# Reordering the head, storing each tile whole, and giving three rows of the late tiles to GpSimd

## The diff under test

- Head: the loads of gate_one and of the first columns of wide_sb move from SyncE's queue to the start of ScalarE's. VectorE computes the first group's total before it starts on the cells of tile 3, and the cells of tile 3 are cut in other pieces, the last one behind VectorE's own seed. Some of TensorE's filler products become shorter or go, and the last 9-row chunk of tile 0 is finished within tile 0.
- Stores: in tiles 18 to 22 the last 7-row chunk was evicted in one ScalarE operation with its two halves of the partitions crossed, and put right by two small stores beside a large one. It is now evicted in two operations, as elsewhere, and each of these tiles is stored whole.
- Rows: in tiles 19 to 23, rows 0 to 2 are computed by GpSimd, in SBUF alone: four products, the bias, and three additions into the output, eight operations of 3 rows. ScalarE's seed and VectorE's taps start at row 3 there, and the edge column at row 3 too. The store of such a tile also waits for these rows.

```diff
--- before.py
+++ after.py
@@ -47,6 +47,7 @@
 TAIL = TILES - AHEAD - 1
 DIAGS = 3
 EARLY_DIAG = TAIL + 1
+POOL_ROWS = 3
 LAST = NGROUP - 1
 QUARTER = HW // 4
 GATE_HALF = QUARTER // 2
@@ -103,21 +104,20 @@
 S_END = S_ABOVE + C
 
 
-def crossed(k, c):
-    return TAIL <= k < TILES - 1 and c == S_CHUNKS - 1
-
-
 def stores(k):
-    return 3 if k == 0 or crossed(k, S_CHUNKS - 1) else 1
+    return 3 if k == 0 else 1
 
 
 def landed(k):
     return 16 * sum(stores(j) for j in range(k % OUT_BUFS, k, OUT_BUFS))
 
 
+def top_d(k):
+    return POOL_ROWS if k > TAIL else 0
+
+
 def evictions(k, c):
-    return (sum(1 if crossed(j, i) else 2 for j in range(k) for i in range(S_CHUNKS))
-            + sum(1 if crossed(k, i) else 2 for i in range(c)))
+    return 2 * (S_CHUNKS * k + c)
 
 
 def b_rows(c):
@@ -167,6 +167,7 @@
         coef = sb("coef", [P, 2, PER, TAPS])
         diag = sb("diag", [P, DIAGS, TAPS, HALF])
         edges = sb("edges", [P, 2, 2, H])
+        shares = sb("shares", [P, TAPS - 1, POOL_ROWS * W])
         expo = sb("expo", [P, 1])
         rs_chan = sb("rs_chan", [C, 1])
         rs_gate = sb("rs_gate", [P, 1])
@@ -329,6 +330,9 @@
         tap2_done = sem("tap2_done")
         d_out = sem("d_out")
         edge_begun = sem("edge_begun")
+        shares_done = sem("shares_done")
+        pool_rows_sum = sem("pool_rows_sum")
+        pool_rows_out = sem("pool_rows_out")
         edge_out = sem("edge_out")
 
         block = ctx.enter_context(nc.Block())
@@ -336,9 +340,6 @@
 
         @block.sync
         def _(sp):
-            sp.dma_start(gate_one[:, :], early.rearrange("(q j t) e -> q j (t e)", j=1, t=PER).broadcast_to(
-                [QUAD, GROUP, PER * E_END])).then_inc(gate_one_in, 16)
-            sp.dma_start(wide_sb[:, 0:W_BIAS], wide[:, 0:W_BIAS]).then_inc(ident_in, 16)
             for t in range(PER):
                 sp.dma_start(image0[:, t, :], x_image0[t]).then_inc(image0_in[t], 16)
 
@@ -349,12 +350,6 @@
             def store(k, first=0, end=H):
                 sp.dma_start(out_tiles[k // PER, k % PER][:, first * W:end * W],
                              xout[:, k % OUT_BUFS, first * W:end * W]).then_inc(stored[k % OUT_BUFS], 16)
-
-            def store_crossed(k, first, end):
-
-                for own, other in (HALVES, HALVES[::-1]):
-                    sp.dma_start(out_tiles[k // PER, k % PER][own, first * W:end * W],
-                                 xout[other, k % OUT_BUFS, first * W:end * W]).then_inc(stored[k % OUT_BUFS], 16)
 
             load(0).then_inc(loaded[0], 16)
             load(1).then_inc(loaded[1], 16)
@@ -374,12 +369,10 @@
                 if k + IN_BUFS < TILES:
                     load(k + IN_BUFS).then_inc(loaded[k % IN_BUFS], 16)
                 sp.wait_ge(d_out, k + 1)
+                if top_d(k) > 0:
+                    sp.wait_ge(pool_rows_out, k - TAIL)
                 sp.wait_ge(s_out, evictions(k, S_CHUNKS))
-                if crossed(k, S_CHUNKS - 1):
-                    first, end = s_rows(S_CHUNKS - 1)
-                    store(k, 0, first)
-                    store_crossed(k, first, end)
-                elif k == 0:
+                if k == 0:
                     store(k, 0, TOP_B)
                     store(k, b_rows(2)[0], H)
                 else:
@@ -440,6 +434,42 @@
                 eng.tensor_tensor(diag[:, k % DIAGS, :, :], eye.rearrange("p (a f) -> p a f", a=1).broadcast_to([P, TAPS, HALF]),
                                   each.broadcast_to([P, TAPS, HALF]), ALU.mult).then_inc(pool_diag_done, 1)
 
+            def share(k, which, slot):
+
+                rows, cols, ocols = window(0, POOL_ROWS, which)
+                to = shares[:, slot, :].rearrange("p (r c) -> p r c", c=W)[:, :, ocols]
+                n = W - 1
+                eng.tensor_tensor(to, grid(k)[:, rows, cols],
+                                  weight(k, which).rearrange("p (r c) -> p r c", r=1).broadcast_to([P, POOL_ROWS, n]),
+                                  ALU.mult).then_inc(shares_done, 1)
+
+            def add_share(k, which, slot, done):
+
+                ocols = window(0, POOL_ROWS, which)[2]
+                part = shares[:, slot, :].rearrange("p (r c) -> p r c", c=W)[:, :, ocols]
+                to = result(k)[:, 0:POOL_ROWS, ocols]
+                eng.tensor_tensor(to, to, part, ALU.add).then_inc(done, 1)
+
+            def pool_rows(k):
+
+                turn = k - TAIL - 1
+                to = xout[:, k % OUT_BUFS, 0:POOL_ROWS * W]
+                eng.tensor_tensor(to, above_rows(k, 0, POOL_ROWS), weight(k, UP).broadcast_to([P, POOL_ROWS * W]),
+                                  ALU.mult).then_inc(pool_rows_sum, 1)
+                share(k, LEFT_UP, 0)
+                share(k, RIGHT_UP, 1)
+                share(k, LEFT, 2)
+                pool.wait_ge(pool_rows_sum, 4 * turn + 1)
+                eng.tensor_tensor(to, to, bias[:, k % PER:k % PER + 1].broadcast_to([P, POOL_ROWS * W]),
+                                  ALU.add).then_inc(pool_rows_sum, 1)
+                pool.wait_ge(pool_rows_sum, 4 * turn + 2)
+                pool.wait_ge(shares_done, 3 * turn + 3)
+                add_share(k, LEFT_UP, 0, pool_rows_sum)
+                pool.wait_ge(pool_rows_sum, 4 * turn + 3)
+                add_share(k, RIGHT_UP, 1, pool_rows_sum)
+                pool.wait_ge(pool_rows_sum, 4 * turn + 4)
+                add_share(k, LEFT, 2, pool_rows_out)
+
             for k in range(TILES):
                 if k + 1 < TILES and k + 1 != EARLY_DIAG:
                     diagonals(k + 1)
@@ -447,16 +477,19 @@
                     pool.wait_ge(stored[k % OUT_BUFS], landed(k))
                 n = TOP_S
                 if k >= TAIL:
+                    top = top_d(k)
                     pool.wait_ge(loaded[k % IN_BUFS], 16 * (k // IN_BUFS + 1))
                     for part, which in ((0, UP), (1, RIGHT_UP)):
-                        eng.tensor_tensor(edges[:, k % 2, part, 0:n], grid(k)[:, 0:n, part], weight(k, which).broadcast_to([P, n]),
-                                          ALU.mult).then_inc(edge_begun, 1)
+                        eng.tensor_tensor(edges[:, k % 2, part, top:n], grid(k)[:, top:n, part],
+                                          weight(k, which).broadcast_to([P, n - top]), ALU.mult).then_inc(edge_begun, 1)
                     pool.wait_ge(edge_begun, 2 * TAIL + 3 * (k - TAIL) + 2)
-                    eng.tensor_tensor(edges[:, k % 2, 0, 0:n], edges[:, k % 2, 0, 0:n], edges[:, k % 2, 1, 0:n],
+                    eng.tensor_tensor(edges[:, k % 2, 0, top:n], edges[:, k % 2, 0, top:n], edges[:, k % 2, 1, top:n],
                                       ALU.add).then_inc(edge_begun, 1)
                     pool.wait_ge(edge_begun, 2 * TAIL + 3 * (k - TAIL) + 3)
-                    eng.tensor_tensor(result(k)[:, 0:n, 0], edges[:, k % 2, 0, 0:n],
-                                      bias[:, k % PER:k % PER + 1].broadcast_to([P, n]), ALU.add).then_inc(edge_out, 1)
+                    eng.tensor_tensor(result(k)[:, top:n, 0], edges[:, k % 2, 0, top:n],
+                                      bias[:, k % PER:k % PER + 1].broadcast_to([P, n - top]), ALU.add).then_inc(edge_out, 1)
+                    if top > 0:
+                        pool_rows(k)
                     continue
                 pool.wait_ge(edge_begun, 2 * k + 2)
                 eng.tensor_tensor(result(k)[:, 0:n, 0], edges[:, k % 2, 0, 0:n], edges[:, k % 2, 1, 0:n],
@@ -625,22 +658,22 @@
             dve.wait_ge(mask_set, 1)
             dve.wait_ge(filt_mm, 1)
             weigh_cells(0)
+            total_step(0)
             dve.wait_ge(loaded[PER], 16)
-            sum_direct(PER, 0, 3)
-            total_step(0)
-            sum_direct(PER, 3, 5)
+            sum_direct(PER, 0, 2)
             gained_step(0)
-            sum_direct(PER, 5, DCT).then_inc(cells_done, 1)
+            sum_direct(PER, 2, 4)
             dve.wait_ge(wide_in, 16)
             coef_steps(0)
             dve.wait_ge(coef_done, 1)
             dve.wait_ge(pad_zeroed, 1)
             vec.tensor_scalar(acc_d(), above_rows(0, 0, D_ROWS), weight(0, UP), bias[:, 0:1],
                               ALU.mult, ALU.add).then_inc(seeded_d, 1)
+            sum_direct(PER, 4, DCT).then_inc(cells_done, 1)
 
             def tap(k, which):
 
-                irows, cols, ocols = window(0, D_ROWS, which)
+                irows, cols, ocols = window(top_d(k), D_ROWS, which)
                 if which == LEFT_UP:
                     dve.wait_ge(seeded_d, k + 1)
                 elif which == RIGHT_UP:
@@ -649,8 +682,8 @@
                     dve.wait_ge(tap2_done, k + 1)
                     if k >= OUT_BUFS:
                         dve.wait_ge(stored[k % OUT_BUFS], landed(k))
-                acc = acc_d().rearrange("p (r c) -> p r c", c=W)[:, :, ocols]
-                to = result(k)[:, 0:D_ROWS, ocols] if which == LEFT else acc
```

(20 more changed lines are left out.)

## The program it belongs to

```python
# layer 0
g   = relu(bn2(einsum('nchw,oc->nohw', x, wg1))).mean((2, 3))
xg0 = (relu(tanh(g @ wg2.T + bg2)) + beta)[0]              # image 0 alone
# xg0 gives every channel one of 32 cosine bases (7 x 7): filt
xp  = x.reshape(n, c, 7, 8, 7, 8).mean((3, 5))             # 49 cells of each image and channel
y   = relu(bn1((xp * filt).sum((2, 3)) @ w1d[:, :, 1].T + b1d))
x   = x * y[:, :, None, None] + x
# layer 1
t   = relu(bn(x.mean((2, 3)) @ w1.T))
wt  = (t @ w2.T + b2).reshape(b * 96, 1, 3, 3) * mask      # taps left-up, up, right-up, left
out = conv(x.reshape(1, b * c, h, w), wt, padding=1, groups=b * 96) + bias
```

## Baseline

| what | value |
|---|---|
| timed runs, median (lowest to highest) | 201.74 us (201.43 to 202.69) |
| profiled execution, its own time | 202.76 us |
| its span in the trace | 200.9 us |
| granted TensorE clock, mean | 0.983 of full speed |
| busy over the span: TensorE, VectorE, ScalarE, GpSimd | 92%, 84%, 74%, 66% |
| transfer engines' busy share: 0 to 34 us, 34 to 155 us, 175 to 195 us | 0.93, 1.01, 0.67 to 0.87 |
| VectorE, one tap of 15 rows / last tap of a 9-row chunk (means) | 1.08 us / 0.73 us |
| ScalarE, seed of 15 rows / of 9 rows / one eviction of a 7-row chunk | 1.05 us / 0.77 us / 0.58 us |
| GpSimd, fold of 1568 elements / diagonals of a tile | 3.5 us / 0.62 us |
| step from one tile to the next at VectorE, tiles 21 to 23 | 5.45 us |

### Profiler output for the unedited kernel

One profiled execution on the slowest core, in us unless ns is written; L12 is line 12 of the kernel. 1 busy time (PEld: TensorE's weight loads), 2 busy tenths in 40 slices (PEclk: granted clock), 3 DMA queues, 4 the chain that ended last, 5 costly groups with the idle time before them and its releaser, 6 DMA issues.

```text
span 200.9 us, 4458 instructions
## 1 busy us (share of the span) xinstructions
PE 183.9 (92%) x1678; PEld 104.0 (52%) x1678; DVE 168.1 (84%) x265; ACT 148.4 (74%) x249; POOL 132.5 (66%) x113
## 2 busy tenths in 40 slices
PE   7999999998999999999999999996889799999940
PEld 3548663645645564456445654553546355566520
DVE  3419778999999989999999999996997799889970
ACT  2021017779999989998999899989696796689840
POOL 0333019998699979997999789769767893083000
PEclk9999996999999999999999999999999999999996
DMA  5999999999999999999999999999999999967797
GB/s 125 358 427 421 429 427 436 412 421 367 402 420 427 413 432 440 410 424 430 420 415 420 414 415 420 430 410 406 420 415 436 437 418 424 378 258 299 288 364 276
DMA packets 9621, 79.26 MB, mean 395 GB/s; under 512 B 1248, under 2 KB 2528, under 8 KB 3712
## 3 DMA queue, kind: packets, MB, share of 16 engines
q1 hardware_dynamic: 9440, 78.88, 95.9%
q10 hardware_dynamic: 160, 0.10, 0.2%
HBM read 40.44 MB, written 38.54 MB: 393 GB/s over the span
## 4 chain that ended last, share of the span: by engine, by line
PE 29%; DMA 21%; issue 15%; ACT 12%; DVE 12%; POOL 5%; SPq 3%; DVEq 0%; POOLq 0%; ACTq 0%
DMA xin<-x 21%; PE banks L905 12%; PE banks L914 9%; ACT banks L735 7%; POOL halves L417 4%; ACT xout L769 3%; DVE xout L664 3%; DVE xout L654 2%; PE banks L889 2%; DVE banks L654 2%; PE banks L833 2%; PE banks L896 2%; SPq L346 1%; DVE stats L542 1%; PE banks L875 1%
## 5 line engine op out<-in xcount | busy, mean ns | idle before, releaser
L905 PE MATMUL banks<-xin,diag 64*64 64x495 f32 x576 | 129.7, 584 | 6.6 <-POOL diag L440 5.3
L914 PE MATMUL banks<-xin,diag 64*64 64x385 f32 (+1 forms) x768 | 133.3, 490 | 0.0
L417 POOL TENSOR_TENSOR halves<-xin 128x1568 f32<-128x1568 f32 (+1 forms) x22 | 73.9, 3358 | 27.0 <-DMA xin<-x 27.0
L735 ACT ACTIVATE banks<-xin,wide_sb,coef 128x504 f32<-128x504 f32 x95 | 76.4, 831 | 9.0 <-DVE coef L588 5.0
L914 PEld LDWEIGHTS banks<-xin,diag 64*64 64x64 f32 x768 | 50.2, 133 | 33.7 <-issue 20.6
L769 ACT ACTIVATE xout<-banks,wide_sb 64x392 f32<-64x392 f32 x86 | 50.1, 583 | 8.7 <-PE banks L914 6.7
L664 DVE SCALAR_TENSOR_TENSOR xout<-xin,coef,banks 128x495 f32<-128x495 f32 x72 | 52.2, 725 | 3.8 <-PE banks L905 3.7
L654 DVE SCALAR_TENSOR_TENSOR banks<-xin,coef,banks 128x825 f32<-128x825 f32 x48 | 51.7, 1077 | 2.6 <-ACT banks L735 2.5
L905 PEld LDWEIGHTS banks<-xin,diag 64*64 64x64 f32 x576 | 37.5, 133 | 21.4 <-POOL diag L440 11.0
L422 POOL TENSOR_TENSOR halves<-halves 128x784 f32<-128x784 f32 x18 | 33.3, 1850 | 1.4
L654 DVE SCALAR_TENSOR_TENSOR xout<-xin,coef,banks 128x825 f32<-128x825 f32 x24 | 25.6, 1067 | 0.0
(11 more groups left out here) (83 smaller groups left out, 113.7 us busy)
## 6 DMA issues: line engine op xcount, KB each, us to landing
xin<-x SPq DMA_DIRECT2D x23, 1568.0 KB, 18.5
out<-xout SPq DMA_DIRECT2D x17, 1568.0 KB, 19.5
out<-xout SPq DMA_DIRECT2D x5, 1372.0 KB, 5.1
xout<-x SPq DMA_DIRECT2D x3, 392.0 KB, 4.4
xin<-x SPq DMA_DIRECT2D x1, 1120.0 KB, 14.2
out<-xout SPq DMA_DIRECT2D x10, 98.0 KB, 5.5
out<-xout SPq DMA_DIRECT2D x1, 924.0 KB, 4.5
out<-xout SPq DMA_DIRECT2D x1, 644.0 KB, 10.0
```

Source lines behind the costliest of these rows:

```text
L417: eng.tensor_tensor(halves[:, j % 2, first:end, :], cells[:, :, 0, :], cells[:, :, 1, :], ALU.add).then_inc(once_folded, 1)
L735: return sca.activation(acc, above_rows(k, first, end), ACT.Identity, bias=bias[:, k % PER:k % PER + 1], scale=weight(k, UP))
L905: ins = mm(to[own], diag[own, k % DIAGS, which, :], grid(k)[own, irows, cols], start=False, stop=(which == RIGHT_UP), skip_group_check=True)
L914: ins = mm(to[other], diag[own, k % DIAGS, which, :], grid(k)[own, irows, cols], start=(which == UP), stop=(which == LEFT), skip_group_che ...
```

## Expected

Transfers were taken to bind up to the last loads, then GpSimd to decide: its diagonals at 176.2 - 1.3 = 174.9, plus 22.8 to 197.7, plus 6.5 to a span of 204.2, plus 0.8: 205.0 us, range 201.8 to 207.5.

## On the chip

The kernel now needs 1.1% more time.

The changed kernel takes 203.51 us (median of 15 runs, 203.01 to 207.24) where the kernel before takes 201.74 us in as many: a ratio of 1.0107, interval 1.0078 to 1.0137, so 1.8 us slower. Some executions of most of these kernels are a few per cent longer at a lower granted TensorE clock: the ratios leave them out, the medians and ranges do not, and the trace of the last experiment (tile 20 ahead of the wait) is of such an execution. The profiled execution of the changed kernel took 203.51 us, its median; its span is 201.6 us. The profiled execution of the kernel before took 202.76 us, 1.0 us over its own median, and that matters when the two traces are laid side by side.

A forecast was written before the change was run, and what follows sets the result against it.

The forecast's parts named there:

- The head: Kernel start: two small transfers on another queue issue image and tile loads earlier, bringing the last group's coefficients 1.3 us earlier.
- VectorE gains little from three rows fewer: Tail: about 0.6 us a tile less on VectorE's taps, but ScalarE's second eviction of 0.58 us keeps cadence near 5.45 us.
- GpSimd's chain: Tail, from the diagonals of tile 21: three diagonals 1.8 us, four edges 4.6, four tiles' new rows 16.4, together 22.8 us.
- the other outcome that was named: Tail: new operations about 0.35 us each, GpSimd ends near 193.7, about with VectorE; 201.0 us; chances faster 0.10, same 0.18.
- The end after GpSimd: Kernel end: the last large store waits for GpSimd at 197.7, and the span ends 6.5 us later, at 204.2.
- From span to timed run: Last step of the sum: timed runs stand 0.8 us over the span, so 204.2 becomes 205.0 us.

## Review

### Why the prediction was right, and which sizes were off

**The main cause.** The change made the kernel slower because GpSimd, in the order of its program, waited for the last group's coefficients (the tap weights of tiles 21 to 23, from which it makes the diagonals of tile 21) before it began the edge column and the new three rows of tile 20, and then had four tiles of rows to make, one after the other: 22.15 us from the start of those diagonals to its end. It ended at 196.13 us, 4.1 us after VectorE, whom it was to relieve, and the last large store waited for it for those 4.1 us. With the three rows as the only change the kernel took 205.18 us (ratio 1.0157), with everything but the rows 200.19 us (0.9947), and with all of it but tile 20's rows put ahead of the wait 201.15 us (0.9925): there GpSimd ended 17.1 us after the coefficients, 0.5 us before VectorE. The rows alone cost 1.6%, and the new head alone (two small loads moved to ScalarE's queue, the first steps of VectorE and TensorE reordered) gives back 0.8%; the whole change cost 1.1%.

**The head: 1.3 us less, forecast.** With two small loads off SyncE's queue, the tile loads were to start earlier and the full transfers to carry that to the last coefficients. This held in kind and about in size. The first tile's load is issued 1.31 us earlier (2.70 against 4.01 us), and with the new head alone the kernel took 200.56 us, a ratio of 0.9923 (0.9882 to 0.9965), or 1.6 us less. The time travels in the transfers and not in when loads are issued: the last load is issued at nearly the same time (134.44 and 134.70 us), but lands after 22.5 us and not 24.5, and the last fold, which waits for it, began at 157.05 us where it began at 159.26. A part of that 2.2 us may not be the change's, since the profiled execution of the kernel before was 1.0 us slower than its median. What the moved loads give and what the reordered steps give was not separated.

**VectorE gains little from three rows fewer, forecast.** The outcome held: from the coefficients to its end it needed 18.0 us instead of 18.2. The reason given, a second eviction that ScalarE gets in each tile, is not borne out: with the second evictions and all 15 rows at VectorE it took 18.2 us as well, and with the rows at GpSimd but without the second evictions 18.0 us. A tap over 12 rows takes 0.90 us and not 1.08, so 0.5 us of work a tile did go (0.6 was forecast), but VectorE still waits for ScalarE's seed at the start of each tile (0.46 to 0.56 us; before 0.48 to 0.59), and in the tail TensorE waits 1.7 us for diagonals that stand behind GpSimd's rows, where it waited 0.2. With tile 20's rows ahead of the coefficients TensorE waits 0.2 us again, and VectorE needed 17.6. Which of these holds VectorE back was not tested by itself.

**GpSimd's chain: 22.8 us, forecast.** This is the step that decided, from the coefficients to GpSimd's end, and it held: 22.15 us. An operation on three rows was put at 0.48 us from those on 42, 256 and 1568 elements; the products took 0.46 us and the additions of two full operands 0.54, and the rows of a tile took 3.95 us and not 4.1. That also rules out the other outcome that was named, operations of about 0.35 us each, GpSimd done together with VectorE, and a faster kernel.

**The end after GpSimd: 6.5 us, forecast.** From GpSimd's end to that of the span it was 5.5 us (196.13 to 201.6). The figure had been taken from the kernel before, as the time from VectorE's last operation (194.43) to the end. There the transfer engines were 93% busy in the first microsecond after the last large store was issued (194.5 to 195.5), and it landed after 4.5 us; here they were 47% busy (196.2 to 197.2), and it landed after 3.7 us. That the stores ahead of it made this difference was not tested.

**From span to timed run: 0.8 us, forecast.** This step was wrong. The profiled execution of the kernel before took 202.76 us for a span of 200.9, and that of the changed kernel 203.51 for 201.6, so 1.9 us lie between span and time; the 0.8 us came of comparing the span of an execution 1.0 us over the median with the median. In the sum the misses cancel in part: the coefficients 0.9 us earlier than forecast, the chain 0.65 us and the end 1.0 us shorter make 2.6 us, less 1.1 us for the last step, and so 203.5 us where 205.0 us was forecast. The first and the last of these may have one source: the coefficients had been placed by the same slow execution. The two sizes that are off beyond that, the chain and the end, both err to the slow side, so it is not by their cancelling that the forecast came near.

**A way it could have gone otherwise.** GpSimd and VectorE might have slowed each other down. The trace does not show it: GpSimd's 15 additions took 532 to 539 ns, the last of them after VectorE had ended, and VectorE's short taps took 0.89 to 0.91 us throughout, also while GpSimd stood still before the coefficients. The Trainium skill states in "SBUF — State Buffer", section "Who interferes with whom", that a VectorE instruction with at most one operand in SBUF, outside its fast modes, does not contend with GpSimd; the taps read the image (with one weight a partition) from SBUF and the sums from PSUM, and the trace agrees.

### What to carry to other kernels

Before giving work to an engine that looks idle, lay out its program in order behind the last event that it waits for: here GpSimd's 4.6 us of idle time lay ahead of the last group's coefficients, and the new work behind them. Price the work on the engine that gets it: three rows spared VectorE 0.5 us a tile and cost GpSimd 3.95 us, because their part of ScalarE's seed and of three fused taps of VectorE became eight operations on GpSimd, while on VectorE three rows only lengthen operations that it makes anyway (0.90 us against 1.08). Then compare with the rest of the change alone: with tile 20's rows moved into the idle time the ratio was 0.9925, with the new head alone 0.9923. Take the step from a trace's span to a timed run from that same execution, and look where the profiled execution stands among the timed ones before its times serve as the base of a sum.

### What the runs showed of the hardware

No forecast named the granted clock of TensorE. In the run that put tile 20's rows ahead of the wait for the coefficients, TensorE was busy for 0.33 us of the 2 us from 146 on, waiting for a tile's diagonals behind a late load; its granted clock then read 0.76 of full speed in the next 2 us and 0.50 from 150 to 154 us, the lower of its two levels (1.2 GHz), while it was busy all the time from 150 on. With everything of the change but the rows it was busy for 0.33 us from 140 to 142, and the clock read 0.50 in the next 2 us. In the changed kernel's trace, where the diagonals came as late but TensorE was busy for 1.61 us of the 2 us from 146 on, the clock stayed at 1.00. The Trainium skill describes such a gate in "TensorE: Matmul & The Clock Gate", Part 1: the clock is set by how busy the engine has recently been; the two falls agree. An idle stretch of this kind is not always followed by a fall, though: with the new head alone TensorE did nothing from 138 to 140 us, and its clock read 1.00 there and from 140 to 144. With tile 20's rows first the coefficients came at 177.19 us, in the changed kernel at 173.98; how much of these 3.2 us is the clock and how much the wait ahead of it was not separated.

The transfers moved to ScalarE's queue landed later than on SyncE's: the first columns of wide_sb took 4.6 us from issue to landing where they took 2.6, and VectorE began the gate's weights, which need them, at 6.17 us and not at 4.24. Two other small loads, which ScalarE issued in the kernel before as well, now stand behind them in its queue and took 6.6 and 7.7 us where they took 1.8 and 2.8. The first group's coefficients still came about as early as before (30.23 and 30.32 us); whether that is due to the reordering of VectorE's first steps was not tested.
